# Keys and head copies of a linear attention layer: a minimum on VectorE, another order of the sums, two head copies on ScalarE

## The chip, the cores and the metric

The kernel runs on all 8 cores of one Trainium2 chip, each with its own 256 of the 2048 tokens. The metric is the device time in microseconds of the slowest core. The cores exchange nothing; each also recomputes what it needs of the tokens that stand before its own.

## The reference, cut to what matters

The input x is 4 sequences of 512 tokens by 128 features. A causal linear attention with 16 heads of 8 features comes first, then a layer norm, then a feed-forward layer of 64 routed experts and a shared one, then another layer norm. The part that matters here is the feature map of queries and keys and what uses it:

```python
q = (jax.nn.elu(q) + 1.0) * scale
k = jax.nn.elu(k) + 1.0
attn = jnp.einsum('bhld,bhmd->bhlm', qi, ki) * causal
num = jnp.einsum('bhlm,bhme->bhle', attn, vi) + jnp.einsum('bhld,bhde->bhle', qi, S)
den = attn.sum(-1) + jnp.einsum('bhld,bhd->bhl', qi, Z)
S = S + jnp.einsum('bhmd,bhme->bhde', ki, vi)
Z = Z + ki.sum(axis=2)
```

elu(z) + 1 equals max(z, 0) + exp(min(z, 0)). The kernel computes it in three operations: the negative part, its exponential, and the sum of the positive part and the exponential.

## The kernel before, in words

Each core holds its tokens as columns: 256 columns (OWN), two tiles of 128. Every engine has a program of its own, written out by hand, and runs it in order; semaphores tie them together. TensorE is PE below, ScalarE ACT, VectorE DVE, GpSimd POOL, SyncE SP.

SP issues the loads in the order in_a (tokens and query weights), in_b (key and value weights, the head mask hmask), in_xpre (earlier tokens), in_const, in_pre, then the weights of the feed-forward layer, for which it waits on in_const (L280) and later on finished units.

PE begins with six filler products of a zero tile (keep_warm, L674 to L676, called on L680), which write to a bank that is overwritten later. Then it computes the queries (L682, after in_a), the keys (L684, after in_b), the values (L686) and, for the earlier tokens, keys and values together (prekv, L690, after in_xpre). Two fillers follow (L692), and then the wait for fk (L693). The scores of the first tile (scores(0), L695 to L704) are four groups of 32 rows, one for each quadruple of heads, and wait for fk, for all four head copies qx and so for two semaphores, s_qx of DVE and s_qx_act of ACT (L706, L707). Behind them come the transposes of fk (L712), the states from pk and pv (L717, L719, after pk), the state of the first own tile (L722, which waits for ACT's copies tok and vc), the running sums (L724 to L726), the scores of the second tile, and the products that make up the attention output.

ACT first turns the queries: nq = Relu(-query) (L347), eq = Exp(-nq) (L349). Then the keys, nk = Relu(-key) (L351) and ek = Exp(-nk) (L353). Then it writes the last of the four head copies, qx[3] = fq times column 3 of hmask (L357). For the earlier tokens it computes npk (L361), pv (L362) and epk (L364); then vc, tok, the spread values vx and copies of scores.

DVE computes fq = max(query, 0) + eq (L521), then the head copies qx[0] to qx[2] (L525), then fk = max(key, 0) + ek (L527), then pk (L530) and the masked scores (L467). A head copy is fq with all but one head of each quadruple set to zero, times the scale, so that one product of 512 columns gives the scores of four heads.

The wait lines around the changed place, on DVE:

```python
dve.wait_ge(s_eq, 1)
V.scalar_tensor_tensor(fq[:, :], query_t, 0.0, eq[:, :], ALU.max, ALU.add).then_inc(s_fq, 1)
dve.wait_ge(s_fq, 1)
dve.wait_ge(s_in_b, 16)
```

query_t and key_t lie in PSUM; fq, fk, nk, ek and qx lie in SBUF. After the attention, from about 24 us on, PE runs the feed-forward units nearly without a pause to the end (L797 to L799, L849).

Of the kernel before, what the change touches and what calls it, by code (L numbers as in the profile page):

```python
# [43 lines left out]
HQ = HEADS // QUADS  # L44
# [44 lines left out]
def build(nc, a_in, b_in, x_pre_in, const_in, pre_in, router_in, w_units, out):  # L89
    f32 = mybir.dt.float32  # L90
    f32r = mybir.dt.float32r
    ALU = mybir.AluOpType
    ACT = mybir.ActivationFunctionType
# [3 lines left out]
    with ctx:  # L97
        def sb(name, shape, dt=f32):
            return ctx.enter_context(nc.sbuf_tensor(name, shape, dt))

        def sem(name):
            return ctx.enter_context(nc.semaphore(name))
# [12 lines left out]
        hmask = in_b[:, B_HMASK:B_HMASK + HQ]  # L115
# [14 lines left out]
        nk, ek, fk = sb("nk", [P, OWN]), sb("ek", [P, OWN]), sb("fk", [P, OWN])  # L130
        nq, eq, fq = sb("nq", [P, OWN]), sb("eq", [P, OWN]), sb("fq", [P, OWN])
        qx = sb("qx", [P, HQ, OWN])
# [59 lines left out]
        key_t, query_t, valb = bank[0][:, 0:OWN], bank[1][:, 0:OWN], bank[2][:, 0:OWN]  # L192
# [34 lines left out]
        s_key, s_query, s_val, s_prekv = sem("s_key"), sem("s_query"), sem("s_val"), sem("s_prekv")  # L227
        s_nk, s_ek, s_nq, s_eq = sem("s_nk"), sem("s_ek"), sem("s_nq"), sem("s_eq")
        s_fk, s_fq, s_qx, s_vx = sem("s_fk"), sem("s_fq"), sem("s_qx"), sem("s_vx")
        s_qx_act = sem("s_qx_act")  # L230
# [93 lines left out]
        def _(act):  # L324
            S = nc.scalar
# [21 lines left out]
            S.activation(nq[:, :], query_t, ACT.Relu, scale=-1.0).then_inc(s_nq, 1)  # L347
            act.wait_ge(s_nq, 1)
            S.activation(eq[:, :], nq[:, :], ACT.Exp, scale=-1.0).then_inc(s_eq, 1)  # L349
            act.wait_ge(s_key, 1)  # L350
            S.activation(nk[:, :], key_t, ACT.Relu, scale=-1.0).then_inc(s_nk, 1)  # L351
            act.wait_ge(s_nk, 1)
            S.activation(ek[:, :], nk[:, :], ACT.Exp, scale=-1.0).then_inc(s_ek, 1)  # L353

            act.wait_ge(s_fq, 1)
            act.wait_ge(s_in_b, 16)
            S.activation(qx[:, HQ - 1, :], fq[:, :], ACT.Copy, scale=hmask[:, HQ - 1:HQ]).then_inc(s_qx_act, 1)  # L357

            kv = prekv[:, :].rearrange("p (c k) -> p c k", c=PRE_TILES)
            act.wait_ge(s_prekv, 1)  # L360
# [101 lines left out]
        def _(dve):  # L462
            V = nc.vector
# [53 lines left out]
            


            dve.wait_ge(s_eq, 1)  # L520
            V.scalar_tensor_tensor(fq[:, :], query_t, 0.0, eq[:, :], ALU.max, ALU.add).then_inc(s_fq, 1)  # L521
            dve.wait_ge(s_fq, 1)
            dve.wait_ge(s_in_b, 16)
            for h in range(HQ - 1):
                V.tensor_scalar(qx[:, h, :], fq[:, :], hmask[:, h:h + 1], None, ALU.mult).then_inc(s_qx, 1)  # L525
            dve.wait_ge(s_ek, 1)
            V.scalar_tensor_tensor(fk[:, :], key_t, 0.0, ek[:, :], ALU.max, ALU.add).then_inc(s_fk, 1)  # L527
            dve.wait_ge(s_epk, 1)
            dve.wait_ge(s_pv, 1)
            V.scalar_tensor_tensor(pk[:, :, :], prekv[:, :].rearrange("p (c k) -> p c k", c=PRE_TILES)[:, :, 0:E], 0.0,  # L530
# [137 lines left out]
        def _(pe):  # L668
# [3 lines left out]
            def keep_warm(n, dst=bank[6]):  # L672

                for _ in range(n):  # L674
                    mm(dst[:, :].rearrange("p (k c) -> p k c", k=4), idle[:, :],  # L675
                       idle[:, :].unsqueeze(1).to_broadcast([P, 4, P]), start=True, stop=True, skip_group_check=True)  # L676
# [12 lines left out]
            for c in range(PRE_TILES):  # L689
                last = mm(prekv[:, 2 * E * c:2 * E * c + 2 * E], x_pre[c], wkv, start=True, stop=True)  # L690
            last.then_inc(s_prekv, 1)
            keep_warm(2)  # L692
            pe.wait_ge(s_fk, 1)  # L693

            def scores(t):  # L695

                for g in range(QUADS):
                    if t and g == 1:
                        pe.wait_ge(s_vx, HQ)
                    if t and g > 1:  # L700
                        pe.wait_ge(s_att, 2)
                    rows = slice(QW * g, QW * g + QW)
                    mm(score[t][g][:, :], fk[rows, P * t:P * t + P], qx[rows, :, P * t:P * t + P], start=True,  # L703
                       stop=True).then_inc(s_score, 1)  # L704

            pe.wait_ge(s_qx, HQ - 1)  # L706
            pe.wait_ge(s_qx_act, 1)  # L707
            scores(0)

            pe.wait_ge(s_in_const, 16)  # L710
# [278 lines left out]
```

## Time and profile before

| | us |
|---|---|
| median of 3 runs | 79.72 (79.60 to 79.75) |
| profiled execution, its own time | 79.73 |
| its span, slowest core (6) | 78.1 |
| spans of the 8 cores | 77.4 to 78.1 |
| PE busy on core 6 | 71.6 |
| DVE busy | 50.2 |
| ACT busy | 46.8 |
| POOL busy | 38.7 |

The span runs from the first to the last instruction of a core; the time has a little around it. Busy times are those of the slowest core. Matmuls overlap, so a busy PE is not a PE at its peak. In a timeline row the first number is the start and the second the length, over all the instructions that the row merges; the brackets at its end give the idle time of the engine before it and what ended that.

### The profile page before, as it was taken

The numbers are of one execution on the slowest core, as the hardware profiler recorded it, in microseconds if no ns is written. First come the engines' busy times: TensorE is split into PE (matmuls) and PEld (weight loads), VectorE is DVE, ScalarE is ACT, GpSimd is POOL, SyncE is SP. The second block draws the span as 40 slices with busy tenths as digits, with TensorE's granted clock in tenths as the row PEclk, the third lists the DMA queues.
The fourth block names the chain that finished last, engine by engine and source line by source line (L and its number), as shares of the span: only waits on it lengthen the run. The fifth ranks groups of instructions, "written<-read, shape, count | busy, mean of one in ns | idle before, by whom it ended". The sixth has DMA issues, their size and how long they took to land.

```text
span 78.1 us, 1896 instructions; the slowest of 8 cores (77.4 to 78.1 us)
## 1 busy us (share of the span) xinstructions
PE 71.6 (92%) x570; PEld 63.2 (81%) x570; DVE 50.2 (64%) x131; ACT 46.8 (60%) x92; POOL 38.7 (50%) x33
## 2 busy tenths in 40 slices
PE   2999999989899999999999999999999999999900
PEld 1358394765789999999999999999999999999700
DVE  0007376635536889979998054398988888596270
ACT  0737683586649887976306426777887755694230
POOL 5100014605702999999903673877789542424000
PEclk9999999999999999999999999999999999999999
DMA  0755999999999400006568898930000000000002
GB/s 0 211 158 100 331 303 230 308 309 288 272 316 328 170 0 0 0 0 171 142 152 263 198 264 231 263 142 0 8 0 0 0 8 0 0 0 8 0 0 67
DMA packets 4474, 10.24 MB, mean 131 GB/s; under 512 B 496, under 2 KB 1520, under 8 KB 4464
## 3 DMA queue, kind: packets, MB, share of 16 engines
q1 hardware_dynamic: 4320, 10.05, 44.9%
q8 instruction: 5, 0.08, 0.4%
q10 hardware_dynamic: 144, 0.07, 0.3%
q14 instruction: 5, 0.04, 0.1%
HBM read 9.98 MB, written 0.13 MB: 129 GB/s over the span
## 4 chain that ended last, share of the span: by engine, by line
PE 89%; DVE 3%; issue 3%; ACT 0%; DVEq 0%
PE psum L798 16%; PE psum L797 16%; PE psum L799 16%; PE psum L849 12%; PE psum L829 5%; PE psum L675 5%; PE psum L703 3%; PE psum L740 3%; PE psum L857 2%; PE psum L684 2%; PE psum L690 1%; PE psum L682 1%; PE psum L772 1%; PE psum L686 1%; DVE bns L478 1%
## 5 line engine op out<-in xcount | busy, mean ns | idle before, releaser
L307 POOL TENSOR_TENSOR wl<-raw,wh 128x512 fp32r<-128x512 f32 (+1 forms) x21 | 32.3, 1559 | 16.1 <-ACT wh L332 15.9
L797 PE MATMUL psum<-x1th,wh 128*128 128x256 f32 x84 | 25.1, 299 | 0.0
L798 PE MATMUL psum<-x1th,wl 128*128 128x256 f32 x84 | 23.7, 282 | 0.0
L799 PE MATMUL psum<-x1tl,wh 128*128 128x256 f32 x84 | 23.5, 280 | 0.0
L797 PEld LDWEIGHTS psum<-x1th,wh 128*128 128x128 f32 x84 | 15.9, 189 | 0.2
L798 PEld LDWEIGHTS psum<-x1th,wl 128*128 128x128 f32 x84 | 15.8, 188 | 0.2
L799 PEld LDWEIGHTS psum<-x1tl,wh 128*128 128x128 f32 x84 | 15.9, 189 | 0.0
L332 ACT ACTIVATE wh<-raw 128x512 fp32r<-128x512 f32 (+1 forms) x21 | 15.1, 729 | 0.0
L415 ACT ACTIVATE qx<-psum 128x512 f32<-128x512 f32 x12 | 7.2, 599 | 6.9 <-PE psum L799 6.5
L415 ACT ACTIVATE gates<-psum 128x512 f32<-128x512 f32 x11 | 6.6, 598 | 7.3 <-PE psum L799 4.4
L849 PE MATMUL psum<-att,raw 128*128 128x256 f32 x44 | 10.8, 378 | 0.0
L849 PEld LDWEIGHTS psum<-att,raw 128*128 128x128 f32 x44 | 7.8, 189 | 0.7
L301 POOL TENSOR_SCALAR_AFFINE_SELECT att<-att 128x512 f32<-128x512 f32 x4 | 2.4, 635 | 10.5 <-ACT att L379 10.5
L577 DVE TENSOR_TENSOR att<-att,psum 128x512 f32<-128x512 f32 x10 | 6.5, 678 | 0.6 <-ACT rt L425 0.6
L337 ACT ACT_TABLE_LOAD x4 | 5.1, 1283 | 2.3 <-POOL ones L295 2.2
L572 DVE TENSOR_TENSOR att<-psum,qx 128x512 f32<-128x512 f32 x8 | 5.5, 689 | 1.1 <-ACT qx L415 1.1
L675 PE MATMUL psum<-idle 128*128 128x512 bf16 x12 | 4.5, 503 | 1.5 <-DVE idle L515 1.5
L797 PE MATMUL psum<-hhi,wh 128*128 128x256 f32 x20 | 5.7, 286 | 0.0
L798 PE MATMUL psum<-hhi,wl 128*128 128x256 f32 x20 | 5.6, 282 | 0.0
L799 PE MATMUL psum<-hlo,wh 128*128 128x256 f32 x20 | 5.6, 282 | 0.0
L577 DVE TENSOR_TENSOR psum<-psum,rt 128x512 f32<-128x512 f32 x8 | 5.5, 689 | 0.0
L581 DVE TENSOR_TENSOR hlo<-psum,hhi 128x512 fp32r<-128x512 f32 x8 | 5.4, 681 | 0.0
(127 smaller groups left out, 109.6 us busy)
## 6 DMA issues: line engine op xcount, KB each, us to landing
raw<-w_units SPq DMA_DIRECT2D x23, 384.0 KB, 6.8
in_pre<-pre_in SPq DMA_DIRECT2D x1, 208.5 KB, 3.9
in_a<-a_in SPq DMA_DIRECT2D x1, 192.0 KB, 2.5
in_b<-b_in SPq DMA_DIRECT2D x1, 130.5 KB, 3.5
in_xpre<-x_pre_in SPq DMA_DIRECT2D x1, 128.0 KB, 3.4
in_const<-const_in SPq DMA_DIRECT2D x1, 128.0 KB, 3.6
in_router<-router_in SPq DMA_DIRECT2D x1, 128.0 KB, 4.2
out<-yo SPq DMA_DIRECT2D x1, 64.0 KB, 1.6
```

Source lines behind the costliest of these rows:

```text
L307: G.tensor_tensor(wl[:, u % W_SLOTS, 0:width(u)], raw[:, u % RAW_SLOTS, 0:width(u)], wh[:, u % W_SLOTS, 0:width(u)].bitcast(f32), ALU.subt ...
L332: S.activation(wh[:, u % W_SLOTS, 0:width(u)], raw[:, u % RAW_SLOTS, 0:width(u)], ACT.Copy)\
L337: S.activation(warm[:, n:n + 1], ones[:, 0:1], func).then_inc(s_warm, 1)
L415: S.activation(sil[u % SIL_SLOTS], gbk[u % G_BANKS][:, :], ACT.Silu).then_inc(s_silu, 1)
L572: V.tensor_tensor(hidden(u), ubk[u % U_BANKS][:, :], sil[u % SIL_SLOTS], ALU.mult).then_inc(s_p, 1)
L577: V.tensor_tensor(h, h, (rtb if u < NATIVE else rt[:, :]).unsqueeze(1).to_broadcast([P, CPU, OWN]), ALU.mult).then_inc(s_h, 1)
L581: V.tensor_tensor(hlo[:, u % H_SLOTS, :], hidden(u), hhi[:, u % H_SLOTS, :].bitcast(f32), ALU.subtract).then_inc(s_hlo, 1)
L675: mm(dst[:, :].rearrange("p (k c) -> p k c", k=4), idle[:, :], idle[:, :].unsqueeze(1).to_broadcast([P, 4, P]), start=True, stop=True, ski ...
L797: mm(dst, big, hi, start=start, stop=False, skip_group_check=True)
L798: mm(dst, small, hi, start=False, stop=False, skip_group_check=True)
L799: return mm(dst, big, lo, start=False, stop=stop, skip_group_check=True)
L849: last = mm(outb, raw[:, u % RAW_SLOTS, P * (2 * CPU + c):P * (2 * CPU + c) + P], hidden(u)[:, OWN * c:OWN * c + OWN], start=False, stop=T ...
```

## The change

On DVE a minimum of the keys with zero, nk = min(key, 0), takes the place of ACT's Relu of the negated keys; ek is then Exp(nk) with no scale. The minimum is the first of DVE's operations after the two fills, ahead of fq, and waits for the key. fk moves up, between fq and the head copies. DVE writes the head copies 0 and 1, ACT the copies 2 and 3. PE runs one filler in place of two ahead of its wait for fk, and its waits for the head copies have other counts.

```diff
@@ scalar @@
-            act.wait_ge(s_key, 1)
-            S.activation(nk[:, :], key_t, ACT.Relu, scale=-1.0).then_inc(s_nk, 1)
             act.wait_ge(s_nk, 1)
-            S.activation(ek[:, :], nk[:, :], ACT.Exp, scale=-1.0).then_inc(s_ek, 1)
+            S.activation(ek[:, :], nk[:, :], ACT.Exp).then_inc(s_ek, 1)
 
             act.wait_ge(s_fq, 1)
             act.wait_ge(s_in_b, 16)
-            S.activation(qx[:, HQ - 1, :], fq[:, :], ACT.Copy, scale=hmask[:, HQ - 1:HQ]).then_inc(s_qx_act, 1)
+            for h in range(2, HQ):
+                S.activation(qx[:, h, :], fq[:, :], ACT.Copy, scale=hmask[:, h:h + 1]).then_inc(s_qx_act, 1)
@@ vector @@
+            dve.wait_ge(s_key, 1)
+            V.tensor_scalar(nk[:, :], key_t, 0.0, None, ALU.min).then_inc(s_nk, 1)
             dve.wait_ge(s_eq, 1)
             V.scalar_tensor_tensor(fq[:, :], query_t, 0.0, eq[:, :], ALU.max, ALU.add).then_inc(s_fq, 1)
+            dve.wait_ge(s_ek, 1)
+            V.scalar_tensor_tensor(fk[:, :], key_t, 0.0, ek[:, :], ALU.max, ALU.add).then_inc(s_fk, 1)
             dve.wait_ge(s_fq, 1)
             dve.wait_ge(s_in_b, 16)
-            for h in range(HQ - 1):
+            for h in range(2):
                 V.tensor_scalar(qx[:, h, :], fq[:, :], hmask[:, h:h + 1], None, ALU.mult).then_inc(s_qx, 1)
-            dve.wait_ge(s_ek, 1)
-            V.scalar_tensor_tensor(fk[:, :], key_t, 0.0, ek[:, :], ALU.max, ALU.add).then_inc(s_fk, 1)
@@ tensor @@
-            keep_warm(2)
+            keep_warm(1)
             pe.wait_ge(s_fk, 1)
...
-            pe.wait_ge(s_qx, HQ - 1)
-            pe.wait_ge(s_qx_act, 1)
+            pe.wait_ge(s_qx, 2)
+            pe.wait_ge(s_qx_act, HQ - 2)
             scores(0)
```

## Rows read from the trace of the kernel before

**Rows 1.** the page's chain that ended last, by engine, share of the span.

```profile
PE 89%; DVE 3%; issue 3%; ACT 0%; DVEq 0%
```

**Rows 2.** the spans of the cores, with their mean granted clock.

```profile
core 6: 78.1 us, clock 1.000
```

**Rows 3.** DMA issues of core 6: size, median us to landing.

```profile
in_b<-b_in SPq DMA_DIRECT2D x1, 130.5 KB, 3.5
```

**Rows 4.** timeline of core 6, 3.9 to 10 us: start us, us, engine, line, operation.

```profile
5.13 1.19 PE L684 MATMUL psum<-in_a,in_b 128*128 128x256 f32 x2
...
6.15 0.42 DVE L521 SCALAR_TENSOR_TENSOR fq<-psum,eq 128x256 f32<-128x256 f32 x1 [4.81 <-ACT eq L349]
6.42 0.38 ACT L351 ACTIVATE nk<-psum 128x256 f32<-128x256 f32 x1 [0.39 <-PE psum L684]
6.75 0.88 DVE L525 TENSOR_SCALAR qx<-fq,in_b 128x256 f32<-128x256 f32 x3 [0.18 <-DVE fq L521]
...
6.90 0.42 ACT L353 ACTIVATE ek<-nk 128x256 f32<-128x256 f32 x1
...
7.22 0.49 ACT L357 ACTIVATE qx<-fq,in_b 128x256 f32<-128x256 f32 x1
...
7.55 0.42 DVE L527 SCALAR_TENSOR_TENSOR fk<-psum,ek 128x256 f32<-128x256 f32 x1
...
7.84 0.59 PE L675 MATMUL psum<-idle 128*128 128x512 bf16 x2
8.10 0.38 ACT L361 ACTIVATE npk<-psum 128x256 f32<-128x256 f32 x1 [0.39 <-PE psum L690]
...
8.37 1.14 PE L703 MATMUL psum<-qx,fk 32*128 32x512 f32 x8
...
8.65 0.42 ACT L364 ACTIVATE epk<-npk 128x256 f32<-128x256 f32 x1
...
9.23 0.42 DVE L530 SCALAR_TENSOR_TENSOR pk<-psum,epk 128x256 f32<-128x256 f32 x1 [1.27 <-ACT epk L364]
...
9.91 0.35 PE L717 MATMUL psum<-pv,pk 128*128 128x128 f32 x1
```

**Rows 5.** timeline of core 0, the same stretch.

```profile
4.84 1.06 PE L684 MATMUL psum<-in_a,in_b 128*128 128x256 f32 x2
...
5.62 0.42 ACT L349 ACTIVATE eq<-nq 128x256 f32<-128x256 f32 x1
...
7.54 0.42 DVE L527 SCALAR_TENSOR_TENSOR fk<-psum,ek 128x256 f32<-128x256 f32 x1
...
8.32 1.14 PE L703 MATMUL psum<-qx,fk 32*128 32x512 f32 x8 [0.17 <-issue]
...
8.95 0.42 DVE L530 SCALAR_TENSOR_TENSOR pk<-psum,epk 128x256 f32<-128x256 f32 x1 [0.99 <-ACT epk L364]
...
9.66 0.53 PE L717 MATMUL psum<-pv,pk 128*128 128x128 f32 x3
```

**Rows 6.** timeline of core 4, the same stretch.

```profile
8.32 1.14 PE L703 MATMUL psum<-qx,fk 32*128 32x512 f32 x8 [0.71 <-DVE fk L527]
```

**Rows 7.** timeline from 75 us, core 0 and then core 6.

```profile
75.38 0.41 DVE L490 TENSOR_SCALAR yo<-psum,mv,rstd 128x128 f32<-128x128 f32 x1
...
75.63 0.41 DVE L490 TENSOR_SCALAR yo<-psum,mv,rstd 128x128 f32<-128x128 f32 x1
```

**Rows 8.** timeline of core 6, DVE, 11 to 30 us.

```profile
11.44 0.42 DVE L537 TENSOR_TENSOR sm<-psum,in_pre 128x256 f32<-128x256 f32 x1 [0.56 <-PE psum L722]
11.78 0.15 DVE L538 COPY zs<-psum 128x1 f32<-128x1 f32 x1
...
28.66 0.29 DVE L612 TENSOR_SCALAR choice<-psum 128x128 f32<-128x128 f32 x1
```

**Rows 9.** timeline of core 3, 3.9 to 10 us.

```profile
9.72 0.46 PE L717 MATMUL psum<-pv,pk 128*128 128x128 f32 x2
```

**Rows 10.** timeline of core 6, 0 to 14 us.

```profile
1.48 2.72 PE L675 MATMUL psum<-idle 128*128 128x512 bf16 x6 [1.48 <-DVE idle L515]
```

## The prediction

> **What bounds the kernel now.** I read the chain of waits first: PE carries 89% of it, and the lines of the attention stage stand in it one after another, with next to nothing from other engines [rows 1]. So a shift of PE's start in that stage can reach the end of the kernel. The spans of the cores come next, since the slowest core is the metric: core 6 takes 78.1 us [rows 2]. The profiled execution took 79.73 us, which is that span and 1.63 us around it, and 0.01 over the median of 79.72, so I work against either alike. What a measurement of this kernel can tell from no change is about 0.2%, or 0.16 us.
>
> The timeline says where core 6 loses its time. in_b lands late there, 3.5 us after its issue [rows 3]; the key product L684 starts at 5.13 and ends at 6.32, where core 0 has 4.84 and 5.90 [rows 4, 5]. Yet the first scores (L703) start at 8.37 on core 6 and at 8.32 on core 0. The reader should see why: before the change fk (L527) is the last of five operations on DVE, and it is held by DVE's own queue (fq, three head copies), not by the key. It ends at 7.97 on core 6 and 7.96 on core 0. PE follows fk's end by 0.35 on core 0; core 4, whose fillers were long done, shows the same start after 0.71 idle and names fk [rows 6]. A late key is absorbed.
>
> What makes core 6 last is the other branch. The states (L717) wait for pk, which comes from prekv over npk and epk: pk ends at 9.65 on core 6 and L717 starts 0.26 later, at 9.91. On core 0 L717 starts 1.34 after L703, by PE's own work (8.32 to 9.66) [rows 4, 5]. By that distance core 6 could have started L717 at 8.37 + 1.34 = 9.71; so it has 0.20 us of slack ahead of L717 on the branch that the change touches. From L717 on, all cores march alike: the last yo starts at 75.38 on core 0 and at 75.63 on core 6, 0.25 apart as the two L717 are [rows 7]. So the time is decided by the latest L717 of eight cores, one for one.
>
> **The change, part by part, on core 6.** It removes the Relu of the keys from ScalarE (0.38) and one head copy from DVE (0.35), adds a minimum on DVE and a copy on ScalarE (0.49, the duration of the one there now), and moves fk ahead of the head copies. No DMA moves, and neither SP's nor POOL's queue is touched.
>
> *The minimum on DVE.* The trace has no such operation of 256 columns from PSUM. A single-operand one of 128 columns from PSUM takes 0.29 (L612), and the other PSUM-reading ones of 256 take 0.42 (L521, L537) [rows 4, 8]. The bounds are 0.35 (the copy of 256 columns from SBUF) and 0.42; I take 0.42, as it is nearest in source and size. A dependent start follows an end by 0.10 (L684 to nk) or 0.11 (eq at 6.04 to fq at 6.15). A following independent operation starts 0.34 after a PSUM-reading one began (L537 to L538) [rows 4, 5, 8]; I take 0.35. So nk runs on DVE from 6.43 to 6.85.
>
> *What is queued behind the new wait.* fq stood ready at 6.15, but DVE now waits for the key first. fq runs from 6.78 to 7.20, 0.63 later than before.
>
> *ek.* ScalarE needs nk: 6.85 + 0.10 = 6.95, ending at 7.37, against 6.90 to 7.32. The move of nk gains nothing there, because ScalarE had only been waiting for the key too.
>
> *fk and two head copies.* fk starts 0.11 after ek, 7.48 to 7.90. The copies follow at 7.83 and, 0.27 later (three take 0.88), at 8.10, so the last ends at 8.45. Before, DVE was through at 7.97. The three operations behind ek have replaced one.
>
> *The copies on ScalarE.* They wait for fq: 7.20 plus 0.16 (two waits, as from epk's end at 9.07 to pk at 9.23). The first runs from 7.36, the second starts 0.40 later (neighbours overlap by 0.10: ek at 6.90, the copy at 7.22) and ends at 8.25. That is 0.20 ahead of DVE and costs nothing. Should DVE be faster than I think, they are next. ScalarE is free for npk at 8.16 where it started at 8.10: 0.06 on the branch of pk, so pk would allow L717 at 9.97.
>
> *The filler.* Two of them run from 7.84 to 8.43 on core 6 and could hold PE up to 8.43; one ends near 8.2, ahead of the scores, which now come later. Its removal is hidden: worth nothing, at most 0.05 (8.37 against 8.32).
>
> *Release of PE.* Behind fk two more waits stood, and the hop was 0.35; with the last arrival in the middle of three waits it has one behind it, as pk to L717 has (0.26). I take 0.27: the scores start at 8.72, L717 at 8.72 + 1.34 = 10.06.
>
> **The sum** is 10.06 - 9.91 = +0.15 us, and 79.73 + 0.15 = 79.88. On core 0, with the key at 5.90, the same working gives nk 6.00, fq 6.35, ek 6.52 to 6.94, fk 7.05 to 7.47, copies at 7.40 and 7.67 to 8.02, and scores at 8.29, where they were at 8.32. So on the usual core the edit is about neutral (0.03), and pk there ends at 9.37 and would not let L717 start before 9.63. The edit costs on the core with the late key, and that is the core that counts.
>
> **Row and rule.** The operation that moves to DVE reads PSUM, and the one that moves to ScalarE reads SBUF. The rows price this as 0.42 for 0.38, and as 0.49 for 0.35. The Trainium skill, page "VectorE: DVE Perf Modes", says under Specifications that VectorE sits nearer to SBUF and ScalarE nearer to PSUM, which speaks against both moves, and the rows agree. The same page (The TRN2 errata) has a table by which a VectorE operation from PSUM takes 120 cycles and one per column at 0.96 GHz, an estimate of 0.39 us for the minimum; by it the sum would be +0.12.
>
> **The bounds.** Low: the minimum at 0.35 and the first copy 0.27 behind fk take 0.15 off, the scores start at 8.57, and pk keeps L717 at 9.91 to 9.97: 0 to +0.06. A gain below nothing on this core is excluded by pk. High: DVE starts each copy only when the one ahead has ended (+0.15), ek needs 0.16 after nk (+0.06), PE needs 0.35 (+0.08): L717 at 10.35, +0.44, 80.17.
>
> **Rivals.** *Slower: the wait for the key at the head of DVE's queue decides.* Place: L521 behind nk, and two copies behind fk. It decides from where the last head copy ends after 8.46 (L717 then is over 0.16 late); I have it at 8.45. For it: every upper bound above leads there, and slack against a late in_b is used up. At half of the upper extras it gives +0.30, 80.03; in full 80.17. Against it: the hops in the rows are the short ones. Chance 0.36.
>
> *Faster: the late key is an accident of this execution.* Then the latest L717 would be like core 3's, at 9.72 [rows 9], 0.19 under core 6's, and the new order neutral: 79.54. For it: seven of eight cores had the key in time, and the lowest of three times is 79.60. Against it: all three lie within 0.15, none near 79.54, and this gain would be none of the edit's. Chance 0.10.
>
> *The removed filler lets PE's clock fall.* The granted clock reads 1.000 for core 6 as a whole [rows 2], but the paces show two levels: six fillers at the start take 2.72 us, about 0.43 each, which is 512 columns at 1.2 GHz, and the second of the two late ones adds 0.21 to 0.38, which is 2.4 GHz [rows 4, 10]. If PE ran at the lower level from the scores to the second scores, its 3.5 us of work there would take about 2.5 more: 82.4. Against it: core 4 idled 0.71 ahead of its scores, and its L703 then took no longer than core 6's (both 1.14). Chance 0.02. The Trainium skill, page "TensorE: Matmul & The Clock Gate", advises in its rules for kernels to avoid long idle stretches of PE between bursts.
>
> *The edit does nothing:* PE's fillers or pk cover all of it on every core. It gives 79.73, chance 0.12, within "same".
>
> **How the numbers follow.** My forecast, +0.06 to +0.16 with +0.15 the likeliest, has 0.40. With the rival that does nothing it makes 0.52 for "same"; slower has 0.36 + 0.02 = 0.38, faster 0.10. The predicted time is 79.88. The range runs from 79.60 (half of the faster rival's way) to 80.17 (the upper bound).
>
> **What the changed profile would show.** nk on DVE at about 0.42; fq not before nk on every core; fk ending at 7.90 or earlier; the last head copy on DVE ending near 8.02 on cores with an early key and later by as much as the key is late; L703 named as waiting for DVE's qx and not for fk; ScalarE's two copies earlier. I am wrong if the last release is ScalarE's, if L703 starts ahead of 8.2 on the slowest core, if L717 waits for pk on the slowest core still, or if PE's matmuls of 512 columns lengthen behind the single filler.

## The result, and the profile after

The changed kernel takes 79.99 us (median of 9 runs, 79.84 to 80.47), the kernel before 79.65 (9 runs, 79.46 to 79.75). The ratio is 1.0049, with a 95% interval from 1.0034 to 1.0063; it is not the quotient of the two medians, which is 1.0043. By the medians the changed kernel is slower by 0.34 us. The profiled execution took 80.06 us; the slowest core, now core 4, has a span of 78.4 us. Two of the cores, with the granted clock of each:

```profile
core 4: 78.4 us, clock 1.000
core 5: 78.0 us, clock 1.000
```

**The changed stage came out as worked out, on a core with the key in time.** The timeline of core 5 of the changed kernel (start, length, engine, line, operation, idle time ahead and what ended it) answers to [rows 5]:

```profile
4.84 1.06 PE L685 MATMUL psum<-in_a,in_b 128*128 128x256 f32 x2
...
6.01 0.42 DVE L520 TENSOR_SCALAR nk<-psum 128x256 f32<-128x256 f32 x1 [4.67 <-PE psum L685]
...
6.36 0.41 DVE L522 SCALAR_TENSOR_TENSOR fq<-psum,eq 128x256 f32<-128x256 f32 x1
6.53 0.42 ACT L351 ACTIVATE ek<-nk 128x256 f32<-128x256 f32 x1 [0.50 <-DVE nk L520]
...
6.92 0.91 ACT L356 ACTIVATE qx<-fq,in_b 128x256 f32<-128x256 f32 x2
7.05 0.42 DVE L524 SCALAR_TENSOR_TENSOR fk<-psum,ek 128x256 f32<-128x256 f32 x1 [0.28 <-ACT ek L351]
...
7.39 0.61 DVE L528 TENSOR_SCALAR qx<-fq,in_b 128x256 f32<-128x256 f32 x2
...
8.25 1.14 PE L704 MATMUL psum<-qx,fk 32*128 32x512 f32 x8 [0.35 <-DVE qx L528]
...
8.92 0.42 DVE L531 SCALAR_TENSOR_TENSOR pk<-psum,epk 128x256 f32<-128x256 f32 x1 [0.92 <-ACT epk L363]
...
9.60 0.68 PE L718 MATMUL psum<-pv,pk 128*128 128x128 f32 x4
```

nk starts at 6.01 and takes 0.42, fq follows 0.35 later, ek starts at 6.53, fk at 7.05, the copies at 7.39. The scores wait for DVE's qx and start at 8.25, where they started at 8.32 on this core and on core 0 [rows 5]; the states start at 9.60, where core 0 had 9.66. The working had 6.00, 6.35, 6.52, 7.05, 7.40 and 8.29. This stage is 0.07 us faster, and yet the span of core 5 went from 77.8 to 78.0.

**The slowest core is held by pk.** On core 4 of the changed kernel prekv (L691) was late and the scores were not:

```profile
6.58 1.54 PE L691 MATMUL psum<-in_b,in_xpre 128*128 128x256 f32 x4
...
8.27 1.14 PE L704 MATMUL psum<-qx,fk 32*128 32x512 f32 x8
...
9.35 0.42 DVE L531 SCALAR_TENSOR_TENSOR pk<-psum,epk 128x256 f32<-128x256 f32 x1 [1.36 <-ACT epk L363]
...
10.03 0.68 PE L718 MATMUL psum<-pv,pk 128*128 128x128 f32 x4 [0.25 <-DVE pk L531]
```

prekv takes 1.54 there (its end is at 8.12), against 1.14 on core 5 (6.55 to 7.69). The states wait for pk and start at 10.03, against 9.91 on the slowest core before [rows 4]. That is 0.12 us, and it is not a cost of the new order: pk is held by prekv, as it was.

**The rest arises ten microseconds later.** DVE of core 4 after the change, where the second tile's statistics (bns) are followed by the copy of the first tile's tokens (x1ts), and then the same place on core 6, the slowest before:

```profile
19.42 0.30 DVE L477 BATCH_NORM_STATS2 bns<-psum 128x6 f32<-128x128 f32 x1 [0.50 <-PE psum L773]
19.94 0.29 DVE L495 COPY x1ts<-psum 128x128 f32<-128x128 f32 x1 [0.22 <-issue]
20.15 0.17 DVE L481 BATCH_NORM_AGGREGATE mv<-bns 128x2 f32<-128x6 f32 x1
```

```profile
19.30 0.30 DVE L478 BATCH_NORM_STATS2 bns<-psum 128x6 f32<-128x128 f32 x1 [0.50 <-PE psum L772]
19.52 0.27 DVE L496 COPY x1ts<-psum 128x128 f32<-128x128 f32 x1
19.93 0.18 DVE L482 BATCH_NORM_AGGREGATE mv<-bns 128x2 f32<-128x6 f32 x1
```

Before, the copy starts 0.22 after bns. After, it starts 0.52 after bns, with 0.22 of idle time that the profile calls issue: DVE waited for nothing that it shows. All eight cores have this idle time after the change, and none has it before. TensorE's first feed-forward products wait for this copy. Their start and the start of the first split product, for core 4 after and core 6 before:

```profile
20.49 1.57 PE L830 MATMUL psum<-x1ts,raw 128*128 128x128 f32 x12 [0.63 <-DVE x1ts L495]
...
24.94 0.37 PE L798 MATMUL psum<-x1th,wh 128*128 128x256 f32 x1
```

```profile
20.05 1.57 PE L829 MATMUL psum<-x1ts,raw 128*128 128x128 f32 x12 [0.31 <-DVE x1ts L496]
...
24.50 0.36 PE L797 MATMUL psum<-x1th,wh 128*128 128x256 f32 x1
```

The idle time ahead of the first product went from 0.31 to 0.63, so 0.32 us were added on top of the 0.12; 20.49 is 0.44 behind 20.05, and 24.94 is 0.44 behind 24.50. On core 5 the balance is -0.07 + 0.32 = +0.25, and its split products start at 24.51 where they started at 24.26. From the start of the states to that of the first split product every core took 14.58 to 14.59 us before, and 14.90 to 14.91 after. The executions differ by 0.33 (80.06 to 79.73), less than the 0.44: the last yo still starts 0.46 later (76.09 on core 4, 75.63 on core 6 before), and what was shorter behind it stays open.

### The profile page after: what moved, and what is told of

It reads as the page before. It is cut to its first block, busy times and chain, and to the rows that moved or that the text cites. A ratio compares the mean times of both kernels' runs of the same rounds, so it can differ in the third digit from the quotient of the medians.

```text
span 78.4 us, 1894 instructions; the slowest of 8 cores (77.7 to 78.4 us)
## 1 busy us (share of the span) xinstructions
PE 71.6 (91%) x569; PEld 63.6 (81%) x569; DVE 50.3 (64%) x131; ACT 46.9 (60%) x92; POOL 38.7 (49%) x33
## 3 DMA queue, kind: packets, MB, share of 16 engines
HBM read 9.98 MB, written 0.13 MB: 129 GB/s over the span
## 4 chain that ended last, share of the span: by engine, by line
PE 87%; DVE 4%; issue 3%; ACT 1%; DVEq 0%; ACTq 0%
PE psum L799 16%; PE psum L798 16%; PE psum L800 16%; PE psum L850 12%; PE psum L830 5%; PE psum L676 4%; PE psum L741 3%; PE psum L691 2%; PE psum L858 2%; PE psum L704 1%; PE psum L687 1%; PE psum L685 1%; PE psum L683 1%; PE psum L773 1%; DVE bns L477 1%
```

## The experiments

The theory that this suggests, P: DVE's program pauses for some 0.3 us at a fixed count of instructions from its start. The change adds one wait ahead of x1ts (nk, with its wait for the key, for a head copy that had none). So the pause, which lay behind x1ts, where nobody waits for it, now lies ahead of it. Its rival K is the step on which the prediction rested: the wait for the key at the head of DVE's queue. All ratios are to the kernel before, run beside it on the same chip.

**One wait fewer (e1).** The wait for in_b is covered by the wait for the key.

```diff
             dve.wait_ge(s_fq, 1)
-            dve.wait_ge(s_in_b, 16)
             for h in range(2):
```

> The changed kernel without VectorE's second wait ahead of its head copies (for in_b, which the wait for the key already covers), so VectorE's program has as many instructions ahead of x1ts as before the change. Theory P (a pause of VectorE's program at a fixed place, which the one added wait moved from behind the x1ts copy to ahead of it): the idle time 'issue' of about 0.22 us ahead of x1ts is gone on all eight cores, x1ts starts 0.21 after bns again and not 0.52, and the time falls by 0.25 to 0.35 us, to 79.6 to 79.8. Theory K (the wait for the key at the head of VectorE's queue costs the time on the slowest core): the time stays at that of the changed kernel, 79.9 to 80.1.

Measured: ratio 1.0002 (0.9986 to 1.0018), so at most 0.14 us more than before, no issue time ahead of x1ts on any core, x1ts 0.21 to 0.22 after bns. The loss is gone. The new order itself costs nothing that can be measured, although core 0 of this run had its key late:

```profile
5.13 1.06 PE L684 MATMUL psum<-in_a,in_b 128*128 128x256 f32 x2
...
7.69 0.61 DVE L527 TENSOR_SCALAR qx<-fq,in_b 128x256 f32<-128x256 f32 x2
...
8.55 1.14 PE L703 MATMUL psum<-qx,fk 32*128 32x512 f32 x8 [0.69 <-DVE qx L527]
...
9.14 0.42 DVE L530 SCALAR_TENSOR_TENSOR pk<-psum,epk 128x256 f32<-128x256 f32 x1 [0.84 <-ACT epk L363]
...
9.90 0.61 PE L717 MATMUL psum<-pv,pk 128*128 128x128 f32 x4
```

The key ends at 6.19 and the scores start 2.36 later, the states at 9.90; before, a key that ended at 6.32 had its states at 9.91 [rows 4]. The key was late on both cores, but not equally, so this pair does not measure what the order costs.

**One wait more in the kernel before (e2).** The semaphore rose at the start.

```diff
+            dve.wait_ge(s_idle, 1)
             dve.wait_ge(s_eq, 1)
             V.scalar_tensor_tensor(fq[:, :], ...
```

> The kernel before with one more wait on VectorE, on a semaphore that rose long ago (s_idle), ahead of fq. Nothing else differs. Theory P: x1ts starts some 0.5 us after bns with 0.2 us of idle time named issue, on all cores, and the time rises by 0.25 to 0.35 us. Theory K: no change, within 0.05 us.

Measured: ratio 1.0049 (1.0032 to 1.0067), and the issue time on all eight cores. DVE of core 5 at x1ts:

```profile
19.44 0.30 DVE L478 BATCH_NORM_STATS2 bns<-psum 128x6 f32<-128x128 f32 x1 [0.51 <-PE psum L773]
19.96 0.29 DVE L496 COPY x1ts<-psum 128x128 f32<-128x128 f32 x1 [0.22 <-issue]
```

The whole loss of the change comes back with one wait that passes at once and none of the change's work.

**The same wait behind x1ts (e3).**

```diff
             moments(0, 1)
+            dve.wait_ge(s_idle, 1)
             deviation(0, 1)
```

> The kernel before with the same redundant wait placed behind x1ts and its moments instead. Theory P: x1ts stays ahead of the pause, and the time stays within 0.05 us of before. A rival, that any added wait instruction costs 0.3 us wherever it stands: slower by 0.3 us.

Measured: ratio 1.0013 (0.9994 to 1.0032), x1ts 0.21 to 0.22 after bns everywhere. The interval holds no change and leaves out 0.3 us more. The median lies above the 0.05 us that was expected, which this run can't resolve.

**Two fillers (e4).** The changed kernel with keep_warm(2) in place of keep_warm(1).

> The changed kernel with two fillers ahead of the wait for fk, as before. The prediction priced the filler at nothing, at most 0.05 us. Theory P: the same as the changed kernel, 79.9 to 80.1, the stall ahead of x1ts still there. A rival (the missing filler lowers PE's pace and costs the time): 0.2 us or more is given back.

Measured: ratio 1.0049 (1.0032 to 1.0067), as the changed kernel. The filler is worth nothing that this run can tell, and 0.2 us given back would have shown.

**Two and four more waits in the kernel before (e5, e6).** As e2, with the added line two and four times.

> The kernel before with two more redundant waits on VectorE ahead of fq. Theory P: the pause moves with the count of instructions and not with an operation. It now falls before the wait that belongs to x1ts, still behind bns: x1ts starts 0.5 us after bns again, and the rest is as with one more wait.

> The kernel before with four more redundant waits on VectorE ahead of fq. Theory P: the pause falls ahead of bns, in the half microsecond in which VectorE waits for the output product anyway, or ahead of the operation before it. Then x1ts starts 0.21 after bns, and the time is within 0.08 us of before (four waits that are passed cost next to nothing, as VectorE idles there for the queries). A rival, that each added instruction ahead of the pause costs: slower by 0.3 us or more.

Measured, e5: one time of 80.00, which says nothing beside a kernel before of 79.59 to 80.07 on that chip; x1ts 0.51 to 0.52 after bns on all cores. Measured, e6: ratio 0.9998 (0.9983 to 1.0013). DVE of core 5 in e6:

```profile
19.05 0.30 DVE L478 BATCH_NORM_STATS2 bns<-psum 128x6 f32<-128x128 f32 x1 [0.51 <-PE psum L776]
19.27 0.27 DVE L496 COPY x1ts<-psum 128x128 f32<-128x128 f32 x1
19.46 0.18 DVE L482 BATCH_NORM_AGGREGATE mv<-bns 128x2 f32<-128x6 f32 x1
```

x1ts is back at 0.22 behind bns, and mv follows it by 0.19, where before it took 0.41 (19.52 to 19.93). So before the change a part of the pause stood between x1ts and mv; with four more waits it is out of sight. That it then lies ahead of bns, where DVE has 0.51 of idle time for TensorE, is concluded and not seen: this idle time is as long as before (0.50).

**Only the order (e7).** The kernel before with fk and its wait moved ahead of the three head copies.

> The kernel before with fk moved ahead of its three head copies on VectorE, and nothing else; the count of VectorE's instructions ahead of x1ts is the same. By the prediction's working for a core with the key in time: ek ends at 6.89, fk runs 7.00 to 7.42, the copies start at 7.35, 7.62 and 7.89 and end at 8.23, the scores start at 8.50 where they were at 8.32, the states at 9.84 where they were at 9.66. So 0.18 us longer on such a core, and 0.1 to 0.2 in the time, as the slowest core is often held by pk. Theory P alone: no pause ahead of x1ts, so no more than that.

Measured: ratio 1.0001 (0.9988 to 1.0014). On core 5 the scores start at 8.45 and the states at 9.80 (expected 8.50 and 9.84), so the stage is longer by 0.13 there. The time isn't, which misses the 0.1 to 0.2. The slowest core, 2:

```profile
8.64 1.14 PE L703 MATMUL psum<-qx,fk 32*128 32x512 f32 x8
...
9.50 0.42 DVE L530 SCALAR_TENSOR_TENSOR pk<-psum,epk 128x256 f32<-128x256 f32 x1 [1.25 <-ACT epk L364]
...
10.18 0.68 PE L717 MATMUL psum<-pv,pk 128*128 128x128 f32 x4
```

pk ends at 9.92 and the states follow by 0.26; the scores would have let them start at 8.64 + 1.34 = 9.98. On this core the slack ahead of the states took the loss. That this is why the time did not grow is read from this one execution.

**No wait for pv (e8).** The changed kernel without the line below; the wait for epk behind it covers pv, which ScalarE writes first.

```diff
             dve.wait_ge(s_epk, 1)
-            dve.wait_ge(s_pv, 1)
```

> The changed kernel without VectorE's wait for pv ahead of pk (pv comes from ScalarE ahead of epk, whose wait stays). VectorE's count ahead of x1ts is that of before again, and pk follows epk by one wait in place of two: 0.10 us and not 0.16. Theory P: no pause ahead of x1ts, so 0.3 us under the changed kernel; and on the cores that pk holds 0.06 more, so 0.0 to 0.1 us under the kernel before: 79.55 to 79.75 where before stands at 79.65.

Measured: ratio 0.9993 (0.9980 to 1.0006). On core 5 pk starts 0.10 after epk's end, and 0.17 in the changed kernel. The pause is out of the way; whether the 0.06 also shows in the time is not resolved.

**Both waits gone (e9).** The edits of e1 and e8 together.

> The changed kernel without both redundant waits of VectorE (for in_b ahead of the head copies, for pv ahead of pk): one instruction fewer than before the change ahead of x1ts. Theory P: the pause falls one instruction later than before, behind x1ts, at mv or its wait, and costs nothing. The time is that of the run without the pv wait, 0.9985 to 1.0000 of before. It is the candidate for beating both.

Measured: ratio 1.0027 (1.0011 to 1.0043), which theory P as I had it did not expect. DVE of core 5:

```profile
18.59 0.30 DVE L477 BATCH_NORM_STATS2 bns<-psum 128x6 f32<-128x128 f32 x1 [0.51 <-PE psum L771]
18.81 0.27 DVE L495 COPY x1ts<-psum 128x128 f32<-128x128 f32 x1
19.40 0.18 DVE L481 BATCH_NORM_AGGREGATE mv<-bns 128x2 f32<-128x6 f32 x1 [0.32 <-issue]
```

The pause did fall one instruction later, at mv, and there it isn't free: mv starts 0.59 behind x1ts, with 0.32 of issue time, and the second tile's tokens follow from it. From TensorE's first feed-forward product to its first split product it now takes 4.64 us on core 4 (20.53 to 25.17), and 4.46 in e8 (20.43 to 24.89). So 0.18 us are lost on the second tile's chain. The place behind x1ts is free only as far as a part of the pause hides behind the copy: a gap of 0.41 ahead of mv costs nothing (before against e6), one of 0.59 costs 0.18.

**Three waits more (e10), and the changed kernel again (e11).** e10 is the changed kernel with the redundant wait three times ahead of nk's.

> The changed kernel with three more redundant waits on VectorE ahead of nk: four instructions more than before the change ahead of x1ts, as in the run of before with four more. Theory P: the pause falls in VectorE's idle time ahead of bns, x1ts starts 0.21 after bns, and the kernel is 0.25 to 0.35 us faster than the changed one although it only has instructions added: ratio to before 0.998 to 1.002. Theory K, or any cost of the new order itself: no faster than the changed kernel, ratio 1.004 or more.

> The changed kernel itself, beside the other two on one chip. Theory P: ratio to before 1.003 to 1.006, x1ts 0.52 after bns.

Measured on one chip: e10 1.0004 (0.9988 to 1.0020), e11 1.0045 (1.0028 to 1.0062). DVE of core 5 in e10:

```profile
19.01 0.30 DVE L477 BATCH_NORM_STATS2 bns<-psum 128x6 f32<-128x128 f32 x1 [0.50 <-PE psum L776]
19.23 0.27 DVE L495 COPY x1ts<-psum 128x128 f32<-128x128 f32 x1
```

The same work with three instructions added is faster than without them, and the intervals don't meet. Ordered by the count of instructions ahead of x1ts, relative to the kernel before:

| count | kernels | x1ts behind bns, us | states to first split product, us | ratio |
|---|---|---|---|---|
| -1 | e9 | 0.22, mv 0.59 behind x1ts | 14.76 to 14.78 | 1.0027 |
| 0 | before, e1, e3, e7, e8 | 0.22, mv 0.41 behind x1ts | 14.58 to 14.60 | 1, 1.0002, 1.0013, 1.0001, 0.9993 |
| +1 | the changed one, e2, e4, e11 | 0.52 | 14.89 to 14.92 | 1.0049, 1.0049, 1.0049, 1.0045 |
| +2 | e5 | 0.52 | 14.90 to 14.91 | one time only |
| +4 | e6, e10 | 0.22, mv 0.19 behind x1ts | 14.58 to 14.59 | 0.9998, 1.0004 |

The fourth column holds for all eight cores of each profiled execution. It starts at the states, so it leaves out how late each core's keys and prekv were, and shows the loss by itself.

**The key late on purpose (e12).** e1, with the keys computed behind the values on TensorE.

```diff
-            mm(key_t, wk, x_all, start=True, stop=True).then_inc(s_key, 1)
             for t in range(TILES):
                 last = mm(valb[:, E * t:E * t + E], x_own[t], wv, start=True, stop=True)
             last.then_inc(s_val, 1)
+            mm(key_t, wk, x_all, start=True, stop=True).then_inc(s_key, 1)
```

> The changed kernel without the in_b wait on VectorE (so no pause ahead of x1ts), with TensorE computing the values ahead of the keys: the key is late by 0.4 us (TensorE fast) to 0.85 us (slow) on every core, and nothing else is later (prekv follows both). The prediction's step: in the new order a late key passes through one for one (scores 2.36 to 2.40 us after the key's end), where the kernel before absorbed 0.42 of it. Then on a core with the usual pace the key ends at 6.7, the scores start near 9.1 and the states near 10.4, and the time is 0.3 to 0.6 us over before: ratio 1.004 to 1.008. If the new order absorbed it, the ratio would stay at 1.000.

Measured: ratio 1.0057 (1.0037 to 1.0077). The timeline of core 7:

```profile
5.70 1.06 PE L687 MATMUL psum<-in_a,in_b 128*128 128x256 f32 x2
...
8.26 0.61 DVE L527 TENSOR_SCALAR qx<-fq,in_b 128x256 f32<-128x256 f32 x2
...
8.60 0.36 ACT L360 ACTIVATE npk<-psum 128x256 f32<-128x256 f32 x1
...
9.12 1.14 PE L703 MATMUL psum<-qx,fk 32*128 32x512 f32 x8 [0.74 <-DVE qx L527]
...
9.71 0.42 DVE L530 SCALAR_TENSOR_TENSOR pk<-psum,epk 128x256 f32<-128x256 f32 x1 [0.84 <-ACT epk L363]
...
10.46 0.39 PE L717 MATMUL psum<-pv,pk 128*128 128x128 f32 x2
```

The key ends at 6.76 and the scores start 2.36 later, at 9.12; the states start another 1.34 later, at 10.46. pk is late as well, and not by prekv: ScalarE writes its two head copies behind ek, so npk starts 1.83 to 1.86 behind the key's end on all eight cores, and pk ends 3.36 to 3.41 behind it. In the new order a late key thus reaches the states on both branches, by way of the scores at 3.70 behind the key's end, by way of pk 0.07 earlier (3.37 + 0.26). What it has to outrun is prekv, from whose end to pk's 1.65 us pass where prekv decides (8.12 to 9.77 on core 4 of the changed kernel).

## Why the prediction was right or wrong

The range (79.60 to 80.17) held the time, and that is luck: its upper end was made of slower copies and hops on DVE, none of which the traces of the changed kernel show, and the loss that they do show has no term in it. The forecast said no change, +0.15 us, with 0.52; the time rose by 0.34, on the slower side, which had 0.38. The rival that carried most of that chance was not what happened, either.

- *The durations, hops and spacings* of the changed stage were right: the starts within 0.01 us up to the head copies, their end within 0.02. The minimum took 0.42, as the rows had it, and not 0.39. The release of TensorE was 0.25 (8.00 to 8.25) where I took 0.27.
- *The filler is worth nothing:* right (e4).
- *The new order is neutral on the usual core:* right, -0.07 where I had -0.03.
- *A late key costs 0.15 us:* on such a core the mechanism is right. The changed kernel met the very case on core 1 of e11, where the key ends at 6.32 as on core 6 before:

```profile
5.26 1.06 PE L685 MATMUL psum<-in_a,in_b 128*128 128x256 f32 x2
...
8.67 1.14 PE L704 MATMUL psum<-qx,fk 32*128 32x512 f32 x8 [0.49 <-DVE qx L528]
...
10.02 0.61 PE L718 MATMUL psum<-pv,pk 128*128 128x128 f32 x4
```

  The working had the scores at 8.72 and the states at 10.06; the states are 0.11 behind the 9.91 of before, where I had 0.15. As a term of the time it was mis-sized by more: e1 and e10 measure 0.02 and 0.03 us for all of the new order, with intervals from -0.11 to +0.16, which leave the 0.15 at their edge. The slowest core is the latest of eight in either of two branches, and it is often one with a late prekv, as core 4 here, on which the new order has slack. I took one execution's late core for the rule.
- *"From L717 on, all cores march alike ... one for one"* is the step that failed. It holds among the cores of one kernel (14.58 to 14.59 us from the states to the first split product before, 14.90 to 14.91 after), and I carried it over to another kernel, whose DVE program has one instruction more ahead of x1ts. Those 0.32 us, nearly all of the loss, lie outside every term of the sum. I listed what was queued behind the added wait, but not what the wait, as an instruction, moves further down.
- *Slower by the wait at the head of DVE's queue:* the sign, not the cause. e1 and e10 keep that wait where it is and lose nothing.
- *TensorE's clock:* the scores take 1.14 behind one filler as behind two, and the granted clock is 1.000 on cores 4 and 5, so its pace did not fall. The 2.5 us that I priced a fall at are no sum of rows, and no run tests them.
- *A late core by accident:* which core is last does change (6 before, 4 after), but some core is late each time: in the 13 profiled executions other than e12 the latest states start between 9.91 and 10.58, where a core in time has 9.66. The median of before is 79.65 and not 79.54.
- *The lower bound:* half of the faster rival's way of 0.19 ends at 79.64 and not at 79.60, where the range began; the time lies above both.

No version here beats both kernels beyond doubt. e8 is as fast as the kernel before or up to 0.2% faster, and its ratio lies 0.5% to 0.6% under those of the changed one (1.0049 and 1.0045).

## What to carry to other kernels

Compare the stages that an edit does not touch as well: put the starts of the same operations beside each other and look for the first jump. An idle time named issue, equal on all cores and at one operation, was here the sign that the program's layout had moved and not its work; a wait that passes at once, added or removed ahead of it, told so within one run. And where the metric is the slowest of eight cores, a term worked out on one core counts only as often as that core's branch is the last.

## What the runs showed that I had not expected

DVE's program has a pause of about 0.3 us near its 25th operation that goes by the count of instructions, waits included (no run tells whether by their number or by their place in memory): it costs 0.32 us ahead of the copy, 0.18 ahead of mv, and nothing in idle time. What the pause is stays open. The Trainium skill, page "Advanced Engine Details and Errata" (ISA Cache), tells of an instruction store per engine with two lines of 256 instructions each; a pause at a fixed count would suit a place where instructions are loaded. The runs do not bear that out as it stands. In the program as written x1ts is DVE's 52nd instruction before the change (24 operations and 27 waits stand ahead of it), far from the 256th. And loads of instructions are recorded, but not at the pause. The profile of the changed kernel has two queues for them (transfers, MB, share):

```profile
q8 instruction: 5, 0.08, 0.4%
q14 instruction: 5, 0.04, 0.2%
```

By the traces' DMA records the first load on q8 inside the span starts between 16.7 and 19.8 us, at another time on every core, while the pause keeps to its operation; in the five profiled executions with the pause ahead of x1ts (the changed kernel twice, e2, e4, e5) such a load is under way at it on 11 of 40 cores (on core 4 of the changed kernel it runs from 17.21 to 18.18, and the pause ends at 19.94). The first on q14 starts at 22.7 or later. Which engines the two queues serve is not shown.

ScalarE shows the like: in the changed kernel, with one instruction fewer ahead of it, x1th starts 0.41 after the second x1ts copy has ended (22.13 to 22.54 on core 5), where it was 0.09 before. All eight kernels that have the changed ScalarE program show it on every core (0.39 to 0.42), and the six with the program of before do not (0.09 or 0.10). It costs nothing that can be measured, since e1, e8 and e10 have it and are as fast as the kernel before. That it goes by the count of instructions was not tried on this engine.
